# A mixture-of-experts kernel: the 64 odd rows of the down weights are loaded once, and gate and up weights get halves of their own in the load buffer

## The chip, the cores and the metric

One core of a Trainium2 chip. The metric is device time in microseconds (us) of one launch, the median of several runs.

## The reference

The input has 16 sequences of 64 tokens, 1024 tokens of width 512. Three residual blocks follow each other, each on a layer norm of the tokens: cross attention to a context, self attention with 16 heads, and a mixture of experts. In the last, every token chooses 4 of 32 experts, and it also goes through a smaller expert that two large experts share:

```python
def _moe(x2d, Wg, Wu, Wd, cw):
    g = jnp.einsum('th,ehi->eti', x2d, Wg)
    u = jnp.einsum('th,ehi->eti', x2d, Wu)
    a = jax.nn.silu(g) * u * cw.T[:, :, None]
    return jnp.einsum('eti,eih->th', a, Wd)
large = _moe(x, Wg, Wu, Wd, cw_large)      # 32 experts, inner width 192
small = _moe(x, cWg, cWu, cWd, cw_small)   # 16 experts, inner width 128
return (large + SMALL_SCALE * small)       # added to the tokens
```

All arrays are float32. The gate and up matrices of an expert are 512 x 192, its down matrix is 192 x 512.

## The kernel before

The first part (0 to about 245 us of the profiled span) goes through eight tiles of 128 tokens: both attentions, the gate, and the four choices of every token, which POOL scatters into lists of tokens per expert in DRAM (`scatter`, L576). After it the experts begin.

Each expert handles up to CAP = 208 of its tokens, whose rows POOL gathers by the list (`gather_rows`, L612) and PE transposes. Every float32 operand of the large matmuls is split into a high part of the type fp32r and a low part, the rest: ACT writes the high part with a copy, DVE the low part with a subtraction (`lo`, L1444). A product is then three matmuls, high x high, high x low and low x high.

The inner width of 192 is 128 + 64. The gate and up weights stand side by side in `gu[n]` as 384 columns, that is three blocks of 128: all but the last 64 gate columns; those 64 and the first 64 up columns; the other 128 up columns. The down weights stand in `dn[n]` as two blocks of 128 rows. Block 0 has the rows 64 to 191. Block 1 has the rows 0 to 63 twice, once in partitions 0 to 63 and once in 64 to 127. It meets an activation tile `aT` whose high tile carries in its block 1 the high part of 64 activations in partitions 64 to 127 and their low part in 0 to 63 (L1484). So one matmul over 128 rows gives high x high and low x high of the odd 64 rows, and a second one, with `dn_lo`, gives high x low (and low x low).

The raw weights are loaded by SP into what were the attention's weight buffers: `raw_gu` (L212) of the gate and up weights, where both lie in one row of 384 for each of four chunks, `raw_d` (L213) of the down weights, and `raw_c` and `raw_cd` for the small experts. Buffers alternate between even and odd experts; a small expert is handled with the even one of its two (`first_of_pair`).

The order of the work is written out by hand, one `step(x)` for each engine:

- PE, step x: transposes the rows of expert x+1 (`turn_rows`), `gate_up(x)` (36 matmuls, L913), `down(x-1)` (8 matmuls, or 16 where the expert has more than 128 tokens, L951), and for an even x the small expert's `pair_gate_up` (24 matmuls, L925).
- ACT, step x: `rows_hi(x+1)`, `gu_hi(x+1)` with `raw_c` for an even x+1, `silu(x)`, `d_hi(x)` with `raw_cd` for an even x, `a_hi(x)`, `y_out(x-1)`, then `pair_silu` and `pair_a_hi` for an even x.
- DVE, step x: the low parts in the same order: `rows_lo(x+1)`, `gu_lo(x+1)`, `multiply(x)`, `d_lo(x)`, `a_lo(x)`, `y_out(x-1)`, `pair_multiply` and `pair_a_lo`.
- SP, step x: the list of x+3, `load_gu(x+2)` once `gu_lo(x)` is done, `load_d(x+1)` once `d_lo(x-1)` is done, and the list again for `back`.
- POOL, step x: the gather for x+3, then `add_rows(x-1)`, two indirect DMAs that add rows to the output in DRAM. Each pair of adds waits until all earlier adds have landed.

`gate_up(x)` may begin a block once DVE has multiplied that block of x-1 (L1461, L1464), as it writes the same PSUM bank.

After the last expert a block c of 128 overflow tokens is handled in plain float32, once always and more often only where an expert has more tokens than 208: its weights are loaded by `load_weights_c` into the raw buffers of even experts, and it uses these without a split (`gate_up_c` L973, `down_c` L986). Its add is the last work of the kernel.

Of the kernel before, what the change touches and what calls it, by code (L numbers as in the profile page):

```python
# [23 lines left out]
P = 128  # L24
CREDIT = 2
DMA = 16
# [22 lines left out]
def perceiver_moe(nc, x, ctx_in, mask, w_q, w_k, w_v, w_o, gate_w, Wg, Wu, Wd, cWg, cWu, cWd, out):  # L49
    B, S, D = x.shape  # L50
    M = ctx_in.shape[1]
    E, _, FI = Wg.shape
    CI = cWg.shape[2]
    NC = D // P
# [6 lines left out]
    F2 = FI - P  # L61
# [20 lines left out]
    with ExitStack() as stack:  # L82
        def sb(name, shape, dt=F32):
            return stack.enter_context(nc.sbuf_tensor(name, shape, dt))

        def sem(name):
            return stack.enter_context(nc.semaphore(name))

        def flat(t):
            return t[:, :, :].rearrange("p a b -> p (a b)")  # L90
# [24 lines left out]
        wT = {n: sb(f"{n}T", [P, NC, D]) for n in ("wq", "wk", "wv", "wo")}  # L115
# [15 lines left out]
        xn1T = sb("xn1T", [P, NC, P])  # L131
# [40 lines left out]
        zrow = sb("zrow", [P, D])  # L172
# [25 lines left out]
        pool_chain = sem("pool_chain")  # L198
# [10 lines left out]
        meta = sb("meta", [P, E])  # L209


        raw_gu = [flat(wT[n])[:, 0:2 * NC * FI].rearrange("p (c i) -> p c i", c=NC) for n in ("wq", "wk")]  # L212
        raw_d = [flat(wT["wv"])[:, n * 2 * D:(n + 1) * 2 * D].rearrange("p (k d) -> p k d", k=2) for n in range(2)]  # L213
        raw_c = flat(wT["wo"])[:, 0:2 * NC * CI].rearrange("p (s c i) -> p s c i", s=2, c=NC)
        raw_cd = flat(wT["wo"])[:, 2 * NC * CI:2 * NC * CI + D]

        gu = [[sb(f"gu_{part}{n}", [P, NC, 2 * FI], F32R) for part in ("hi", "lo")] for n in range(2)]
        dn = [[sb(f"dn_{part}{n}", [P, 2, D], F32R) for part in ("hi", "lo")] for n in range(2)]
# [8 lines left out]
        act_a = probs_buf[:, H * S:H * S + 4 * CAP].rearrange("p (k n) -> p k n", k=4)  # L227
# [3 lines left out]
        g_bank = [xb, pair[:, 0, :], pair[:, 1, :]]  # L231
        pair_bank = [pair[:, 1, 0:2 * CAP], vl[:, 0:2 * CAP]]
        y_bank = [qo, ko]
# [5 lines left out]
        d_loaded = [sem("d_loaded0"), sem("d_loaded1")]  # L239
# [25 lines left out]
        sv = {n: sem(n) for n in sc_names}  # L265
# [98 lines left out]
        def spread(ap, dim, n):  # L364

            shape = list(ap.shape)
            return ap.unsqueeze(dim).broadcast_to(shape[:dim] + [n] + shape[dim:])

        def chunks(ap, n):
            return ap.rearrange("p (c n) -> p c n", n=n)  # L370

        @block.sync
        def _(sp):
# [64 lines left out]
            def load_gu(x, dst, q):  # L438

                for s, w in ((0, Wg), (1, Wu)):  # L440
                    sp.dma_start(dst[:, :, s * FI:(s + 1) * FI], w[bass.ds(x, 1)].rearrange("o (p c) i -> (o p) c i", c=NC)).then_inc(q, DMA)

            def load_d(x, dst, q):
                w = Wd[bass.ds(x, 1)].rearrange("o i d -> (o i) d")
                sp.dma_start(dst[:, 0, :], w[FI - P:FI, :]).then_inc(q, DMA)
                for half in range(2):
                    sp.dma_start(dst[half * F2:(half + 1) * F2, 1, :], w[0:F2, :]).then_inc(q, DMA)

            def load_c(x, q):
                for s, w in ((0, cWg), (1, cWu)):  # L450
# [14 lines left out]

            sp.wait_ge(sig["o_done"], T + CREDIT)
            load_gu(0, raw_gu[0], gu_loaded[0])
            load_c(0, c_loaded)
            load_d(0, raw_d[0], d_loaded[0])
            load_cd(0, cd_loaded)  # L470
            load_gu(1, raw_gu[1], gu_loaded[1])
            sp.wait_ge(lists_ready, 1)
            for m in range(3):
# [55 lines left out]
        def _(pool):  # L529
            def power(n, col, t):  # L530
                pool.wait_ge(sig[f"{n}_var"], t + 1 + CREDIT)
                nc.gpsimd.tensor_tensor(rstd[:, col:col + 1], vare[:, col:col + 1], neghalf[:, :],  # L532
                                        ALU.pow).then_inc(sig[f"{n}_rstd"], 1)
# [37 lines left out]
                nc.gpsimd.dma_start(mark_dram[1 + n], zrow[0:DMA, 0:1]).then_inc(added, DMA)  # L571

            power("ln2", 1, 0)
            pool.wait_ge(list_zeroed, DMA)

            def scatter(x):  # L576
# [98 lines left out]
        def _(pe):  # L675
# [297 lines left out]
            def gate_up_c(k):  # L973

                pe.wait_ge(sv["c_xT_done"], k + 1)
                pe.wait_ge(sv["c_w_loaded"], (k + 1) * (8 * DMA))
                for j in range(3):
                    for s in range(1 if j == 1 else 2):
                        for c in range(NC):
                            o = 2 * P if j else s * P  # L980
                            lhsT = raw_gu[0][:, c, o:o + P] if j < 2 else raw_c[:, s, c, :]
                            last = nc.tensor.matmul(g_bank[j][:, s * P:(s + 1) * P], lhsT, xn1T[:, c, :],
                                                    start=(c == 0), stop=(c == NC - 1))
                last.then_inc(sv["c_gu_done"], 1)

            def down_c(k):  # L986

                pe.wait_ge(sv["c_mul_done"], k + 1)
                for j in range(3):
                    rhs = raw_d[0][:, j, :] if j < 2 else raw_cd  # L990
                    last = nc.tensor.matmul(y_bank[0][:, :], act_a[:, j, 0:P], rhs, start=(j == 0), stop=(j == 2))
                last.then_inc(sv["c_y_full"], 1)

            experts(pe, step)
# [14 lines left out]
        def _(act):  # L1009
            for n in "xexp_done qT_done kT_done vsb_done sexp0_done sexp1_done lexp_done".split():  # L1010
                act.sem_inc(sig[n], CREDIT)
            copy = nc.scalar.copy

            def cp(t, name, mode, dst, *after, n=NC):

                b, m = fill_of(t, name, mode)
                act.wait_ge(tp_full[b], m + 1)
                for s, v in after:
                    act.wait_ge(s, v)
                copy(dst, chunks(tp[b], P)[:, 0:n, :]).then_inc(tp_copied[b], 1)  # L1020

            def cp_ctx(t, y, mode, dc):
                cp(t, f"ctx{dc}", mode, chunks(ctxT[:, dc, :], P), (sig["xs_done"], y.t + CREDIT))
# [4 lines left out]
            def cp_w(name, *chunk):  # L1028
                for dc in chunk:
                    cp(0, f"{name}{dc}", "cross", chunks(wT[name][:, dc, :], P))  # L1030
# [74 lines left out]

            def gu_hi(x):
                act.wait_ge(gu_loaded[x.par], (x.half + 1) * (2 * DMA))
                last = copy(gu[x.par][0][:, :, :], raw_gu[x.par])
                if x.first_of_pair:
                    act.wait_ge(c_loaded, (x.half + 1) * (2 * DMA))  # L1110
                    last = copy(cgu[x.pair_par][0][:, :, :, :], raw_c)  # L1111
                last.then_inc(sg["whi_done"], 1)
# [16 lines left out]
                                     ACT.Silu).then_inc(sg["pair_silu_done"], 1)  # L1129

            def d_hi(x):
                act.wait_ge(d_loaded[x.par], (x.half + 1) * (3 * DMA))
                act.wait_ge(sg["y0_full"], x.e - 1 + CREDIT)
                act.wait_ge(sg["y1_full"], x.e - 1 + CREDIT)
                last = copy(dn[x.par][0][:, :, :], raw_d[x.par])
                if x.first_of_pair:
                    act.wait_ge(cd_loaded, (x.half + 1) * DMA)
                    last = copy(cdn[x.pair_par][0][:, :], raw_cd)  # L1138
                last.then_inc(sg["dhi_done"], 1)
# [44 lines left out]
        def _(dve):  # L1184
# [5 lines left out]
            class Chain:  # L1190

                base, k = 0, 0
# [248 lines left out]
            def plain(ap):  # L1441
                return ap.bitcast(F32)

            def lo(parts, src, dst_of=lambda t: t[:]):  # L1444
                return v.tensor_tensor(dst_of(parts[1]), src, plain(dst_of(parts[0])), ALU.subtract)  # L1445
# [4 lines left out]

            def gu_lo(x):
                dve.wait_ge(sg["whi_done"], x.e + 1 + CREDIT)
                last = lo(gu[x.par], raw_gu[x.par], lambda t: t[:, :, :])
                if x.first_of_pair:
                    last = lo(cgu[x.pair_par], raw_c, lambda t: t[:, :, :, :])
                last.then_inc(sg["wlo_done"], 1)
# [16 lines left out]

            def d_lo(x):
                dve.wait_ge(sg["dhi_done"], x.e + 1 + CREDIT)
                last = lo(dn[x.par], raw_d[x.par], lambda t: t[:, :, :])
                if x.first_of_pair:
                    last = lo(cdn[x.pair_par], raw_cd, lambda t: t[:, :])
                last.then_inc(sg["dlo_done"], 1)
# [93 lines left out]
```

## Time and profile before

| | us |
|---|---|
| median of 3 runs | 625.09 |
| lowest and highest run | 622.81, 628.08 |
| the profiled execution: its time | 624.8 |
| the profiled execution: span of its instructions | 622.7 |
| busy in the span: PE | 557.6 (90%) |
| busy: DVE | 409.6 (66%) |
| busy: ACT | 293.1 (47%) |
| busy: POOL | 250.6 (40%) |

The profile is of one execution. Its span runs from the first to the last instruction. PE is the matrix engine, PEld its weight load, DVE the vector engine, ACT the scalar engine, POOL the engine that issues the indirect DMAs, SP the one that issues the plain ones. A line L913 is line 913 of the kernel. An engine that is busy 90% on average may still be idle in whole stages, so the stages are read one by one. The granted clock of PE is given as a share of the full 2.4 GHz.

### The profile page before, as it was taken

The numbers are of one execution on the slowest core, as the hardware profiler recorded it, in microseconds if no ns is written. First come the engines' busy times: TensorE is split into PE (matmuls) and PEld (weight loads), VectorE is DVE, ScalarE is ACT, GpSimd is POOL, SyncE is SP. The second block draws the span as 40 slices with busy tenths as digits, with TensorE's granted clock in tenths as the row PEclk, the third lists the DMA queues.
The fourth block names the chain that finished last, engine by engine and source line by source line (L and its number), as shares of the span: only waits on it lengthen the run. The fifth ranks groups of instructions, "written<-read, shape, count | busy, mean of one in ns | idle before, by whom it ended". The sixth has DMA issues, their size and how long they took to land.

```text
span 622.7 us, 13871 instructions
## 1 busy us (share of the span) xinstructions
PE 557.6 (90%) x4734; PEld 479.6 (77%) x4735; DVE 409.6 (66%) x818; ACT 293.1 (47%) x487; POOL 250.6 (40%) x211
## 2 busy tenths in 40 slices
PE   3799999999999995129999999999999999999991
PEld 3585877868687673129899999999899988999880
DVE  2436567767677667665886668558877688775831
ACT  1333333323242311216677557555776667765530
POOL 5000002122121212542466655565656675666442
PEclk9999999999999999558999999999999999999997
DMA  9810321303121000746787997798788998889552
GB/s 246 226 64 19 104 79 45 121 2 120 42 79 52 2 35 18 203 126 171 209 209 206 233 280 183 184 240 239 201 220 204 253 229 223 207 206 255 141 102 28
DMA packets 94961, 93.56 MB, mean 150 GB/s; under 512 B 30589, under 2 KB 64381, under 8 KB 94928
## 3 DMA queue, kind: packets, MB, share of 16 engines
q1 hardware_dynamic: 81232, 76.26, 42.9%
q0 software_dynamic: 13696, 16.85, 14.3%
q8 instruction: 21, 0.34, 0.2%
q14 instruction: 12, 0.10, 0.1%
HBM read 85.66 MB, written 18.40 MB: 167 GB/s over the span
## 4 chain that ended last, share of the span: by engine, by line
PE 75%; DMA 8%; DVE 5%; issue 4%; ACT 4%; POOL 2%; SPq 1%; ACTq 0%; POOLq 0%; DVEq 0%
PE bank L951 12%; PE bank L913 11%; PE bank L746 9%; PE tpair L688 6%; PE bank L715 6%; PE bank L925 5%; PE pair L925 5%; PE pair L913 5%; PE bank L776 4%; DMA out_dram<-ctx_sb,back 3%; DMA xn<-in_L_attn_w_k_dram 2%; PE bank L738 2%; PE pair L765 2%; PE bank L729 2%; PE tpair L887 2%
## 5 line engine op out<-in xcount | busy, mean ns | idle before, releaser
L622 POOL DMA_INDIRECT out_dram<-ctx_sb,back x64 | 123.8, 1934 | 116.2 <-DMA out_dram<-ctx_sb,back 55.0
L609 POOL DMA_INDIRECT ctx_sb<-xn_scratch,idx x64 | 70.3, 1099 | 35.2 <-issue 25.7
L532 POOL TENSOR_TENSOR rstd<-vare,neghalf 128x1 f32<-128x1 f32 x24 | 13.4, 559 | 161.1 <-DVE vare L1204 160.8
L913 PE MATMUL bank<-xT_hi,gu_hi 128*128 128x208 f32 x256 | 73.6, 288 | 4.5 <-DVE probs_buf L1461 4.5
L913 PE MATMUL bank<-xT_hi,gu_lo 128*128 128x208 f32 x256 | 71.3, 279 | 0.0
L913 PE MATMUL bank<-xT_lo,gu_hi 128*128 128x208 f32 x256 | 71.3, 278 | 0.0
L913 PEld LDWEIGHTS bank<-xT_hi,gu_hi 128*128 128x128 f32 x256 | 50.2, 196 | 5.4 <-DVE probs_buf L1461 4.4
L583 POOL DMA_INDIRECT list_scratch<-entry,slot x32 | 32.7, 1023 | 48.7 <-issue 22.6
L913 PEld LDWEIGHTS bank<-xT_lo,gu_hi 128*128 128x128 f32 x256 | 50.3, 196 | 0.0
L913 PEld LDWEIGHTS bank<-xT_hi,gu_lo 128*128 128x128 f32 x256 | 50.3, 196 | 0.0
L887 PE MATMUL tpair<-ident,ctx_sb 128*128 128x128 f32 x128 | 27.7, 283 | 20.0 <-DMA ctx_sb<-xn_scratch,idx 20.0
L1445 DVE TENSOR_TENSOR gu_lo<-wqT,gu_hi 128x1536 fp32r<-128x1536 f32 x16 | 28.2, 1763 | 19.6 <-ACT cgu_hi L1111 19.4
L1445 DVE TENSOR_TENSOR dn_lo<-wvT,dn_hi 128x1024 fp32r<-128x1024 f32 x32 | 39.1, 1222 | 1.3 <-ACT cdn_hi L1138 0.7
L1128 ACT ACTIVATE probs_buf<-pair 128x416 f32<-128x416 f32 x16 | 8.3, 517 | 66.6 <-PE bank L925 66.6
L951 PE MATMUL bank<-dn_hi,aT_hi 128*128 128x512 f32 x98 | 39.0, 398 | 0.6 <-DVE aT_lo L1445 0.6
L1445 DVE TENSOR_TENSOR xT_lo<-tpair,xT_hi 128x832 fp32r<-128x832 f32 x32 | 32.6, 1019 | 8.9 <-ACT xT_hi L1104 8.9
L951 PE MATMUL bank<-dn_lo,aT_hi 128*128 128x512 f32 x98 | 38.4, 391 | 0.0
L1470 DVE SCALAR_TENSOR_TENSOR probs_buf<-probs_buf,bank 128x416 f32<-128x416 f32 x16 | 9.4, 587 | 43.4 <-ACT probs_buf L1128 43.4
L1104 ACT CAST xT_hi<-tpair 128x832 fp32r<-128x832 f32 x32 | 27.1, 847 | 19.0 <-PE tpair L888 18.8
L913 PE MATMUL pair<-xT_hi,gu_hi 128*128 128x208 f32 x128 | 35.1, 274 | 0.0
L913 PE MATMUL pair<-xT_hi,gu_lo 128*128 128x208 f32 x128 | 35.1, 274 | 0.0
L913 PE MATMUL pair<-xT_lo,gu_hi 128*128 128x208 f32 x128 | 35.1, 274 | 0.0
(227 smaller groups left out, 1539.8 us busy)
## 6 DMA issues: line engine op xcount, KB each, us to landing
wvT<-in_L_ffn_Wd_dram SPq DMA_DIRECT2D x33, 256.0 KB, 6.1
wvT<-in_L_ffn_Wd_dram SPq DMA_DIRECT2D x66, 128.0 KB, 6.5
ctx_sb<-in_ctx_dram SPq DMA_DIRECT2D x8, 1024.0 KB, 5.3
wqT<-in_L_ffn_Wg_dram SPq DMA_DIRECT2D x17, 384.0 KB, 3.8
wqT<-in_L_ffn_Wu_dram SPq DMA_DIRECT2D x17, 384.0 KB, 4.6
wkT<-in_L_ffn_Wg_dram SPq DMA_DIRECT2D x16, 384.0 KB
wkT<-in_L_ffn_Wu_dram SPq DMA_DIRECT2D x16, 384.0 KB
woT<-in_L_ffn_cWg_dram SPq DMA_DIRECT2D x17, 256.0 KB, 4.9
```

What stands on the lines that cost most here:

```text
L583: nc.gpsimd.indirect_dma_start(list_dram, bass.IndirectOffsetOnAxis(ap=slot[:, x.par, k:k + 1], axis=0), entry[:, x.par, k, :], None).then ...
L609: return nc.gpsimd.indirect_dma_start(dst, None, xn_dram, bass.IndirectOffsetOnAxis(ap=at, axis=0), bounds_check=B * S - 1, oob_is_err=False)
L622: return nc.gpsimd.indirect_dma_start(of, bass.IndirectOffsetOnAxis(ap=at, axis=0), src, None, bounds_check=B * S - 1, oob_is_err=False, c ...
L688: last = nc.tensor.transpose(dst, src, ident[0:size, 0:size])
L715: last = nc.tensor.matmul(dst, lhsT[:, c, :], rhs[:, c, :], start=(c == 0), stop=(c == NC - 1))
L746: last = nc.tensor.matmul(dst[:, ec * P:(ec + 1) * P], wT[w][:, dc, ec * P:(ec + 1) * P], xn2T[:, dc, :], start=(dc == 0), stop=(dc == NC ...
L887: nc.tensor.transpose(rows_ps[:, c, 0:P], xg[x.par][:, 0, c * P:(c + 1) * P], ident[:, :])
L913: last = nc.tensor.matmul(dst, lhsT(pw, c), xT[px][:, c, x.par, :], start=(c == 0 and n == 0), stop=(c == NC - 1 and n == 2))
L925: last = nc.tensor.matmul(pair_bank[s], cw[pw][:, s, c, :], xT[px][:, c, :, :].rearrange("p a n -> p (a n)"), start=(c == 0 and n == 0), s ...
L951: last = nc.tensor.matmul(y_bank[blk][:, :], lhsT, rhs, start=(n == 0), stop=(n == len(terms) - 1))
L1104: copy(xT[0][:, :, x.par, :], rows_ps[:, :, 0:CAP]).then_inc(sg["xhi_done"], 1)
L1445: return v.tensor_tensor(dst_of(parts[1]), src, plain(dst_of(parts[0])), ALU.subtract)
```

## The change

The gate weights of an expert get one half of `raw_gu`, the up weights the other, where before each partition held four rows of 192 gate and 192 up values in turns. Each partition of one load is then 768 values on end (3072 bytes) and was four runs of 192 (768 bytes). The copies to `gu` bring the parts to the same places as before through a view of the target (`gate_and_up`).

The rows 0 to 63 of the down weights are loaded only once, to partitions 64 to 127 of block 1. ACT makes the high part of both halves of that block from them, in three copies where there was one. DVE subtracts block 0 and the upper half of block 1 on their own. The lower half of block 1 in `dn_lo` is zero from the start: POOL writes it once, early in the attention part. Block c reads its weights from the new places.

```diff
-        raw_gu = [... "p (c i) -> p c i", c=NC) for n in ("wq", "wk")]
+        raw_gu = [... "p (s c i) -> p s c i", s=2, c=NC) for n in ("wq", "wk")]
+        def gate_and_up(t):
+            return t[:, :, :].rearrange("p c (s i) -> p s c i", s=2)
 def load_gu:
-                    sp.dma_start(dst[:, :, s * FI:(s + 1) * FI], ...)
+                    sp.dma_start(dst[:, s, :, :], ...)
 def load_d:
                 sp.dma_start(dst[:, 0, :], w[FI - P:FI, :]).then_inc(q, DMA)
-                for half in range(2):
-                    sp.dma_start(dst[half * F2:(half + 1) * F2, 1, :], w[0:F2, :]).then_inc(q, DMA)
+                sp.dma_start(dst[F2:P, 1, :], w[0:F2, :]).then_inc(q, DMA)
 POOL, behind the second norm of tile 0:
+            for n in range(2):
+                nc.gpsimd.tensor_copy(dn[n][1][0:F2, 1, :], zrow[0:F2, :]).then_inc(pool_chain, 1)
+            pool.wait_ge(pool_chain, 17)
             pool.wait_ge(list_zeroed, DMA)
 def gate_up_c:
-                            o = 2 * P if j else s * P
-                            lhsT = raw_gu[0][:, c, o:o + P] if j < 2 else raw_c[:, s, c, :]
-                            last = nc.tensor.matmul(g_bank[j][:, s * P:(s + 1) * P], lhsT, xn1T[:, c, :], ...)
+                            dst, g, u = g_bank[j][:, s * P:(s + 1) * P], raw_gu[0][:, 0, c, :], raw_gu[0][:, 1, c, :]
+                            if j == 0 and s == 1:
+                                pieces = [(dst[0:F2, :], g[:, P:FI]), (dst[F2:P, :], u[:, 0:F2])]
+                            else:
+                                pieces = [(dst, (g[:, 0:P], u[:, F2:FI], raw_c[:, s, c, :])[j])]
+                            for rows, lhsT in pieces:
+                                last = nc.tensor.matmul(rows, lhsT, xn1T[:, c, :], ...)
 def down_c:
-                    last = nc.tensor.matmul(y_bank[0][:, :], act_a[:, j, 0:P], rhs, ...)
+                    rows = slice(F2, P) if j == 1 else slice(0, P)
+                    last = nc.tensor.matmul(y_bank[0][:, :], act_a[rows, j, 0:P], rhs[rows], ...)
 ACT, gu_hi and d_hi:
-                last = copy(gu[x.par][0][:, :, :], raw_gu[x.par])
+                last = copy(gate_and_up(gu[x.par][0]), raw_gu[x.par])
-                last = copy(dn[x.par][0][:, :, :], raw_d[x.par])
+                hi, raw = dn[x.par][0], raw_d[x.par]
+                copy(hi[:, 0, :], raw[:, 0, :])
+                copy(hi[0:F2, 1, :], raw[F2:P, 1, :])
+                last = copy(hi[F2:P, 1, :], raw[F2:P, 1, :])
 DVE, gu_lo and d_lo:
-                last = lo(gu[x.par], raw_gu[x.par], lambda t: t[:, :, :])
+                last = lo(gu[x.par], raw_gu[x.par], gate_and_up)
-                last = lo(dn[x.par], raw_d[x.par], lambda t: t[:, :, :])
+                lo(dn[x.par], raw_d[x.par][:, 0, :], lambda t: t[:, 0, :])
+                last = lo(dn[x.par], raw_d[x.par][F2:P, 1, :], lambda t: t[F2:P, 1, :])
```

The counts that are waited for on the semaphores of the loads go down with the number of loads, from 3 to 2 for an expert and from 8 to 7 for block c.

## Rows read from the trace of the kernel before

**Rows 1.** The page: busy time, share of the span, instructions of each engine.
```profile
PE 557.6 (90%) x4734; PEld 479.6 (77%) x4735; DVE 409.6 (66%) x818; ACT 293.1 (47%) x487; POOL 250.6 (40%) x211
```

**Rows 2.** Stretches: length, busy us (instructions) of PE, PEld, DVE, ACT, POOL; PEclk, DMA share, GB/s.
```profile
245.00:280.00 35.00, 7.32 (x35) 6.44 (x36) 22.18 (x64) 5.15 (x7) 15.75 (x15) 0.52 0.53 151
...
320.00:340.00 20.00, 20.00 (x142) 18.84 (x141) 15.14 (x21) 13.48 (x21) 13.47 (x8) 1.00 0.85 216
...
582.00:623.00 41.00, 27.48 (x166) 23.55 (x165) 14.44 (x24) 10.80 (x21) 16.68 (x10) 0.90 0.45 96
```

**Rows 3.** PE's waits, 240 us to the end: us in total, times, longest us.
```profile
PE bank L913 <- DVE probs_buf L1461: 4.5, 5, 0.9
```

**Rows 4.** Chain of what ended last, 426 to 444 us: start us, us, what.
```profile
434.28 0.53 ACT probs_buf L1128
...
442.02 0.39 DVE probs_buf L1461
```

**Rows 5.** Groups of one shape, 280 to 582 us: busy us, mean ns | idle before, releaser.
```profile
L1445 DVE TENSOR_TENSOR dn_lo<-wvT,dn_hi 128x1024 fp32r<-128x1024 f32 x30 | 36.6, 1221 | 1.1 <-ACT cdn_hi L1138 0.7
L1135 ACT CAST dn_hi<-wvT 128x1024 fp32r<-128x1024 f32 x30 | 31.5, 1051 | 0.7
L1445 DVE TENSOR_TENSOR xT_lo<-tpair,xT_hi 128x832 fp32r<-128x832 f32 x30 | 30.6, 1019 | 7.3 <-ACT xT_hi L1104 7.3
L1445 DVE TENSOR_TENSOR gu_lo<-wqT,gu_hi 128x1536 fp32r<-128x1536 f32 x15 | 26.4, 1763 | 19.4 <-ACT cgu_hi L1111 19.4
L1104 ACT CAST xT_hi<-tpair 128x832 fp32r<-128x832 f32 x31 | 26.3, 847 | 4.4 <-PE tpair L888 4.2
L1108 ACT CAST gu_hi<-wqT 128x1536 fp32r<-128x1536 f32 x15 | 22.2, 1478 | 0.0
L1445 DVE TENSOR_TENSOR cdn_lo<-woT,cdn_hi 128x512 fp32r<-128x512 f32 x15 | 10.3, 684 | 0.0
L1116 ACT ACTIVATE probs_buf<-bank 64x208 f32<-64x208 f32 x30 | 10.3, 342 | 0.3
L1138 ACT CAST cdn_hi<-woT 128x512 fp32r<-128x512 f32 x15 | 9.2, 615 | 0.0
```

**Rows 6.** DVE's wait for the small expert's silu, in total (15 times), and the shortest.
```profile
DVE probs_buf L1470 <- ACT probs_buf L1128: 39.8, 15, 4.1
...
290.82 0.59 DVE L1470 SCALAR_TENSOR_TENSOR probs_buf<-probs_buf,bank 128x416 f32<-128x416 f32 x1 [1.24 <-ACT probs_buf L1128]
```

**Rows 7.** DMA traffic from 252 to 262 us in 40 slices of 0.25 us.
```profile
GB/s 6 0 37 40 58 111 218 353 347 366 363 344 361 374 382 393 372 393 394 369 388 402 385 295 131 156 262 238 262 237 297 352 349 338 332 326 320 338 326 269
```

**Rows 8.** Timeline of POOL, attention part: start us, us, what, idle before.
```profile
4.73 1.27 POOL L560 TENSOR_SCALAR_AFFINE_SELECT lower<-lower 128x1024 bf16<-128x1024 bf16 x1
...
35.17 0.55 POOL L532 TENSOR_TENSOR rstd<-vare,neghalf 128x1 f32<-128x1 f32 x1 [5.35 <-DVE vare L1204]
```

**Rows 9.** Chain of what ended last, between attention and experts.
```profile
252.41 5.97 DMA list_scratch<-entry,slot
...
263.89 2.11 DMA list_scratch<-entry,slot
```

**Rows 10.** The same chain at the end of the experts.
```profile
579.80 0.67 DVE dn_lo L1445
...
586.74 7.86 DMA out_dram<-ctx_sb,back
...
597.47 4.20 DMA out_dram<-ctx_sb,back
```

**Rows 11.** Timeline of the end, block c: PE, DVE and POOL.
```profile
605.34 1.95 PE L982 MATMUL pair<-xn1T,woT 128*128 128x128 f32 x16
...
612.43 0.75 DVE L1532 TENSOR_SCALAR ctx_sb<-bank,idx_c 128x512 f32<-128x512 f32 x1 [3.06 <-DMA out_dram<-ctx_sb,back]
...
615.39 1.55 POOL L622 DMA_INDIRECT out_dram<-ctx_sb,idx_c  x1 [3.65 <-DMA out_dram<-ctx_sb,back]
```

More of the change, by code:

```diff
@@ L209, in perceiver_moe @@
         meta = sb("meta", [P, E])
-        raw_gu = [flat(wT[n])[:, 0:2 * NC * FI].rearrange("p (c i) -> p c i", c=NC) for n in ("wq", "wk")]
+        raw_gu = [flat(wT[n])[:, 0:2 * NC * FI].rearrange("p (s c i) -> p s c i", s=2, c=NC) for n in ("wq", "wk")]
         raw_d = [flat(wT["wv"])[:, n * 2 * D:(n + 1) * 2 * D].rearrange("p (k d) -> p k d", k=2) for n in range(2)]
@@ L440, in load_gu @@
                 for s, w in ((0, Wg), (1, Wu)):
-                    sp.dma_start(dst[:, :, s * FI:(s + 1) * FI], w[bass.ds(x, 1)].rearrange("o (p c) i -> (o p) c i", c=NC)).then_inc(q, DMA)
+                    sp.dma_start(dst[:, s, :, :], w[bass.ds(x, 1)].rearrange("o (p c) i -> (o p) c i", c=NC)).then_inc(q, DMA)
             def load_d(x, dst, q):
@@ L975, in gate_up_c @@
                 pe.wait_ge(sv["c_xT_done"], k + 1)
-                pe.wait_ge(sv["c_w_loaded"], (k + 1) * (8 * DMA))
+                pe.wait_ge(sv["c_w_loaded"], (k + 1) * (7 * DMA))
                 for j in range(3):
@@ L979, in gate_up_c @@
                         for c in range(NC):
-                            o = 2 * P if j else s * P
-                            lhsT = raw_gu[0][:, c, o:o + P] if j < 2 else raw_c[:, s, c, :]
-                            last = nc.tensor.matmul(g_bank[j][:, s * P:(s + 1) * P], lhsT, xn1T[:, c, :],
-                                                    start=(c == 0), stop=(c == NC - 1))
+                            dst, g, u = g_bank[j][:, s * P:(s + 1) * P], raw_gu[0][:, 0, c, :], raw_gu[0][:, 1, c, :]
[4 more added lines that the diff above has]
+                            for rows, lhsT in pieces:
+                                last = nc.tensor.matmul(rows, lhsT, xn1T[:, c, :], start=(c == 0), stop=(c == NC - 1))
                 last.then_inc(sv["c_gu_done"], 1)
@@ L990, in down_c @@
                     rhs = raw_d[0][:, j, :] if j < 2 else raw_cd
-                    last = nc.tensor.matmul(y_bank[0][:, :], act_a[:, j, 0:P], rhs, start=(j == 0), stop=(j == 2))
+                    rows = slice(F2, P) if j == 1 else slice(0, P)
+                    last = nc.tensor.matmul(y_bank[0][:, :], act_a[rows, j, 0:P], rhs[rows], start=(j == 0), stop=(j == 2))
                 last.then_inc(sv["c_y_full"], 1)
@@ L1131, in d_hi @@
             def d_hi(x):
-                act.wait_ge(d_loaded[x.par], (x.half + 1) * (3 * DMA))
+                act.wait_ge(d_loaded[x.par], (x.half + 1) * (2 * DMA))
                 act.wait_ge(sg["y0_full"], x.e - 1 + CREDIT)
                 act.wait_ge(sg["y1_full"], x.e - 1 + CREDIT)
-                last = copy(dn[x.par][0][:, :, :], raw_d[x.par])
+                hi, raw = dn[x.par][0], raw_d[x.par]
+                copy(hi[:, 0, :], raw[:, 0, :])
+                copy(hi[0:F2, 1, :], raw[F2:P, 1, :])
+                last = copy(hi[F2:P, 1, :], raw[F2:P, 1, :])
                 if x.first_of_pair:
```

## The prediction, made before the changed kernel was run

> **What bounds the kernel now.** The page's first part [rows 1] has PE busy for 90% of the span. That is an average over stages, so the table by stretches comes next [rows 2]. In the middle of the experts, 320 to 340 us, PE is busy for all 20.00 us at the full clock, while the DMA engines are at 0.85 of their time: near full, but it is PE that sets the pace. The two ends are otherwise. Between attention and experts (245 to 280 us) PE works 7.32 of 35 us, and at the end (582 to 623 us) 27.48 of 41.
>
> Next PE's waits [rows 3]: among the experts it stands 5 times in all, 4.5 us together, for the multiply L1461. The chain of waits shows what lies before such a stand [rows 4]: ACT's silu of the small expert at 434.28, then ACT's and DVE's splits of the next rows and gate and up weights, and the multiply at 442.02. This chain goes through `gu_hi` and `gu_lo`, not through `d_hi` or `d_lo`, which come in the same order only behind them.
>
> At both ends the chain runs over indirect DMAs: a scatter that takes 5.97 us to land while the first weights are loaded, against 2.11 us for the last one [rows 9], and an add to the output that takes 7.86 us while the weights of block c are loaded, against 4.20 us for the next [rows 10]. These are the places where fewer or larger transfers can be worth something.
>
> **Gate and up, load.** Each partition of a load is one run of 3072 bytes and was four of 768. What that is worth on the DMA engines: the first loads pass in the order gate and up, small gate and up, down, small down, gate and up of expert 1 [rows 7]. By their bytes the first (768 KB) falls on the slices at 344 to 374 GB/s, the following ones with runs of 2048 bytes on those at 369 to 402, the last on those at 320 to 352. I take 345 for runs of 768 bytes, and for 3072, which no row shows, 390, near the top of the 2048-byte slices. An expert's 786 KB then take 2.0 us where they took 2.3: 0.3 us less. The Trainium skill (DMA: Bandwidth & Descriptors, Specifications) puts the smallest transfer at line rate at 512 bytes. By that rule the 768-byte runs lose nothing and this 0.3 us is nought; the slices speak for some loss, but not plainly, as other traffic lies beside them.
>
> **Down, load.** 131 KB and one DMA less for an expert, at 387 GB/s 0.34 us. Together the DMA engines have 0.6 us less to do for an expert. While PE is full that is worth nothing: what hides it is PE itself, and no wait for a weight load stands in the loop. SP issues one DMA less, ahead of the list loads; nobody waits there either.
>
> **Gate and up, splits.** ACT and DVE go through 1536 values with a target in strides of 192. These are on the chain of the stands, so a price per run would count. The nearest rows are the row splits, whose target is in runs of 208 [rows 5]. DVE: 684 ns for 512 values and 1221 for 1024 make 1.05 ns a value plus 147 ns; that gives 1019 for 832 values (read 1019, in runs) and 1758 for 1536 (read 1763, on end). ACT: 615 and 1051 make 0.85 ns plus 179; 832 values would be 887 (read 847, in runs), 1536 would be 1487 (read 1478). So a run costs nothing: 0, with bounds 0 and 0.1 us for each of the five stands, 0.5 us.
>
> **Down, split on ACT.** One copy of 1051 ns becomes three of 512 columns, 615 ns each, be it on 64 or 128 partitions: +0.79 us an expert. The shift from partitions 64 up to 0 up is free by the silu L1116, which has one and takes 342 ns for 208 values where the line above gives 356 [rows 5]. Behind `d_hi` are queued `a_hi`, `y_out` and for even experts `pair_silu`; for ACT's output `d_lo` on DVE waits. **On DVE** 1221 ns become 2 x 684: +0.15 us. So DVE can be up to 0.94 us later at its next waiting place, the multiply of the small expert L1470. It stands there 15 times for 39.8 us, a mean of 2.65 us, as PE's pair matmuls are not yet done; the shortest stand is 1.24 us, at the very first pair [rows 6]. The cover holds everywhere, by 0.3 us at the narrowest. For odd experts `a_hi` waits for the multiply anyway. Cost 0; if the cover went it would be 0.94 us x 32. Only at the end does `d_lo` lie on the chain itself [rows 10]: +0.15 us, once.
>
> **POOL's zeros.** Two copies of 64 x 512 and a wait, behind the second norm of tile 0. No row shows one; the longest plain operation on POOL, 1024 columns, took 1.27 us [rows 8], the norm's 0.55. Two are 1.1 to 2.5 us, and POOL next works at 35.17 after 5.35 us idle: 0. Queued behind is only the norm of tile 1, which is not asked for before that.
>
> **The start of the experts.** The scatter lands at 258.4, just where the first loads have drained (the slices at 131 and 156 GB/s [rows 7]). With 0.3 us and 0.34 us less in front, I take -0.5 us. Bounds: -1.5, if the gathers behind it also gain on the loads of expert 2, and +1.0, if larger pieces hold the scatter up.
>
> **The end.** The add of 7.86 us shares the engines with block c's weights, which lose 0.6 us: -0.5. Block c itself has four more float32 matmuls (the two halves): 16 took 1.8 us from start to start, so +0.45 us. Its row ends at 613.18 (612.43 + 0.75) and its add begins to be issued about 614.6, when the adds before have landed [rows 11]: 1.4 us of room. With the adds 0.5 us earlier and c 0.45 later, 0.45 us of it is left; that caps the gain at 0.9 us. So bounds -0.9 and, if the adds are held up instead, +1.8.
>
> **Sum**, against the profiled execution's own 624.8 us (span 622.7 and 2.1 us around it): -0.5 at the start, +0.15 and -0.5 at the end: 623.95. The median of the runs stands 0.3 above that execution, so I forecast 624.2 us, no change that can be told.
>
> **The rivals.**
>
> *Larger pieces hold up the indirect DMAs.* If a POOL piece waits for one SP piece in turn on its engine, that wait goes from 36 ns (768 bytes at a sixteenth of 345 GB/s) to 126 ns (3072 at a sixteenth of 390). The four scatter DMAs of 128 rows are 32 pieces on each of 16 engines: +2.9 us at the start; the two adds of 208 rows are 13: +1.2 at the end. 624.2 + 1.0 + 4.1 = 629.3. For it: both DMAs do take far longer beside loads. Against it: much of what they meet are 2048-byte pieces now and after. The Trainium skill (DMA: Bandwidth & Descriptors, Queues, rings and completion order) has each engine go round between the queues by packets of several descriptors; with that, this wait grows with the bytes of a packet, not of one piece.
>
> *ACT's longer down split comes through* (slower). Place: `d_hi`, before `pair_silu`. It decides once ACT and DVE lose more than the 1.24 to 4.1 us they now stand in even steps, as where the copies on 64 partitions or with a shift cost twice as much. Full price 0.94 x 32 = 30 us, 654; where it eats only half the experts, the odd ones being free by `a_hi`'s wait, 639. Against it: all rows of the splits lie on one line.
>
> *The contention goes* (faster). If the adds and the scatter landed as without loads, 3.7 us (7.86 - 4.20) and 3.9 us (5.97 - 2.11) go: 617 us. Against it: 90% of the bytes of the loads stay.
>
> *The run stays 768 bytes in the DMA*, as it is still written in four rows: then 0.3 us at each end is not gained, 624.7. Against it: the small gate load, in the same form, moves in 2048-byte runs by its speed.
>
> **Chances.** Forecast 0.70; larger pieces 0.12 (624.2 to 629.3); down split 0.06; contention gone 0.06; run unchanged 0.06. About 1%, 6.2 us, is what a measurement of this kernel can tell from no change. The terms alone, from the median of 625.1 with +0.15, reach from 622.9 (-1.5, -0.9) to 628.6 (+1.0, +1.8, +0.5). The three runs lie up to 2.3 us below and 3.0 above their median, so the range is 620.8 to 628.6. Faster by over 1%: 0.06; within 1%: 0.87; slower: 0.07 (the down split and the far end of the larger pieces).
>
> **What would show it.** In the profile after: `dn_hi` as three groups at about 615 ns, x32 each; `dn_lo` as two at 684; `gu_hi` and `gu_lo` unchanged within 20 ns; DVE's stands at L1470 shorter by 0.5 to 0.9 each but still 15; PE's stands before L913 still about five with 4 to 5 us; packets under 2 KB fewer by 33,792 (33 sets of gate and up weights of 1,024 runs); the scatter and the first add about 0.5 us shorter. The prediction is wrong if PE's stands grow beyond 10 us, if the last add is issued after block c's row and not after the adds, or if the middle, 320 to 560 us, takes another time than before.

## The result, and the profile after

The changed kernel takes 629.07 us (median of 22 runs, 624.44 to 633.49), the kernel before 624.61 us in the 22 runs beside them (622.16 to 628.08). The ratio is 1.0061, 95% interval 1.0041 to 1.0082: 4.5 us slower, clear of noise, and 0.5 us above the top of the forecast range. It is under 1%, which was forecast as "no change"; the forecast of 624.2 us missed it by 4.9 us and had the sign of both ends wrong.

The page of the changed kernel (busy time, then DMA packets and queue q1, the loads by SP):

```profile
PE 559.8 (89%) x4742; PEld 479.8 (76%) x4743; DVE 417.0 (66%) x850; ACT 318.2 (51%) x551; POOL 258.4 (41%) x213
...
DMA packets 66979, 89.24 MB, mean 142 GB/s; under 512 B 30062, under 2 KB 30062, under 8 KB 66945
...
q1 hardware_dynamic: 53248, 71.93, 37.5%
```

The change does what it says. No packet between 512 bytes and 2 KB is left, 4.3 MB fewer are moved, and ACT works 25 us more [rows 1]. The groups of one shape among the experts (280 to 582 us; mean ns | idle before):

```profile
L1457 DVE TENSOR_TENSOR gu_lo<-wqT,gu_hi 128x1536 fp32r<-128x1536 f32 x15 | 26.4, 1759 | 19.4 <-ACT cgu_hi L1120 19.4
L1117 ACT CAST gu_hi<-wqT 128x1536 fp32r<-128x1536 f32 x15 | 22.2, 1477 | 0.0
L1457 DVE TENSOR_TENSOR dn_lo<-wvT,dn_hi 128x512 fp32r<-128x512 f32 x30 | 20.6, 688 | 12.8 <-ACT cdn_hi L1150 12.8
L1145 ACT CAST dn_hi<-wvT 128x512 fp32r<-128x512 f32 x30 | 18.7, 622 | 0.7
L1146 ACT CAST dn_hi<-wvT 64x512 fp32r<-64x512 f32 x30 | 18.6, 619 | 0.3
L1147 ACT CAST dn_hi<-wvT 64x512 fp32r<-64x512 f32 x30 | 18.5, 618 | 0.4
```

`gu_hi` and `gu_lo` cost what they cost before [rows 5]; the strides are free. The three copies cost 619 to 622 ns each, on 64 partitions as on 128.

The same stretches as in [rows 2], then two short ones in block c (last three columns: PEclk, DMA share, GB/s):

```profile
245.00:280.00 35.00, 5.53 (x28) 4.56 (x27) 22.83 (x64) 4.30 (x6) 15.64 (x15) 0.55 0.46 141
320.00:340.00 20.00, 20.00 (x143) 18.84 (x142) 15.54 (x23) 15.02 (x25) 13.26 (x9) 1.00 0.74 207
582.00:623.00 41.00, 32.74 (x194) 26.08 (x193) 17.27 (x31) 14.62 (x28) 16.57 (x10) 0.89 0.40 89
612.00:616.00 4.00, 2.89 (x4) 0.80 (x4) 0.87 (x3) 0.04 (x1) 0.74 (x1) 0.71 0.42 66
616.00:620.00 4.00, 2.60 (x3) 0.50 (x2) 0.75 (x1) 0.00 (x0) 0.00 (x0) 0.50 0.00 0
```

In the middle PE is full as before, and the DMA engines fell from 0.85 to 0.74 of their time for nothing. PE's work between attention and experts begins later, and at the end it is busy longer, partly at the half clock (0.50, 1.2 GHz).

One profile is one execution, so all profiles were cut at the same events of the timeline: DVE's list slots of tile 6 (the attention part ends), ACT's copy of expert 1's gathered rows, its silu of the first and of the last small expert, the last add, the end. Mean us of each part, from 4 profiles of the kernel before and 3 of the changed one:

| | attention | to expert 1's rows | to first silu | to last silu | to last add | to the end |
|---|---|---|---|---|---|---|
| before | 247.95 | 31.75 | 10.05 | 302.08 | 24.03 | 7.33 |
| changed | 249.25 | 32.70 | 10.66 | 302.07 | 26.32 | 7.26 |
| spread before | 246.4 to 249.0 | 31.6 to 31.8 | 9.5 to 10.9 | 301.7 to 303.1 | 23.4 to 25.4 | 7.2 to 7.4 |
| spread changed | 247.6 to 251.8 | 32.3 to 32.9 | 10.4 to 10.9 | 302.0 to 302.1 | 26.1 to 26.6 | 7.1 to 7.5 |

Two parts stand clear of their spread: the way to expert 1's rows (+0.95) and the end (+2.3). The 300 us in the middle did not move. The six differences add up to 5.1 us, where the medians are 4.5 us apart. The attention part (+1.3) and the way to the first silu (+0.6) are the rest of it; there the two kernels' spreads overlap.

**The start.** Of the chain of waits between attention and experts, the scatter and the gather of expert 1:

```profile
253.29 6.09 DMA list_scratch<-entry,slot
...
274.33 5.12 DMA ctx_sb<-xn_scratch,idx
```

The scatter takes 6.09 us (5.97 before [rows 9]), no gain. The gather of expert 1, which the prediction did not price by itself, takes 5.12 us; in the kernel before it took 3.98, 3.98, 3.98 and 4.12 us, in the three profiles of the changed one 5.12, 4.99 and 5.05. PE waits for it.

**The end.** Timelines of ACT, DVE and PE at the last expert, changed kernel (idle before in brackets):

```profile
597.99 0.62 ACT L1145 CAST dn_hi<-wvT 128x512 fp32r<-128x512 f32 x1
598.62 0.62 ACT L1146 CAST dn_hi<-wvT 64x512 fp32r<-64x512 f32 x1
599.26 0.62 ACT L1147 CAST dn_hi<-wvT 64x512 fp32r<-64x512 f32 x1
...
599.91 1.40 DVE L1457 TENSOR_TENSOR dn_lo<-wvT,dn_hi 128x512 fp32r<-128x512 f32 x2 [1.06 <-ACT dn_hi L1147]
...
602.15 0.50 PE L956 MATMUL bank<-dn_hi,aT_hi 128*128 128x512 f32 x1 [1.63 <-DVE aT_lo L1457]
...
613.11 3.49 PE L1000 MATMUL bank<-wvT,probs_buf 128*128 128x512 f32 x4 [2.23 <-DVE probs_buf L1537]
616.53 2.07 PE L1000 MATMUL bank<-woT,probs_buf 128*128 128x512 f32 x2
```

The same two waits in the kernel before:

```profile
596.82 1.22 DVE L1445 TENSOR_TENSOR dn_lo<-wvT,dn_hi 128x1024 fp32r<-128x1024 f32 x1 [0.23 <-ACT dn_hi L1135]
...
598.89 0.50 PE L951 MATMUL bank<-dn_hi,aT_hi 128*128 128x512 f32 x1 [0.62 <-DVE aT_lo L1445]
```

Behind the last expert no `pair_gate_up` follows that would cover ACT. Already before, DVE waited 0.23 us there for `d_hi`, so what ACT takes longer goes through to PE: the wait ahead of the last down matmuls grows from 0.62 to 1.63 us. Block c comes after them on PE, and its down matmuls met the half clock. The chain of waits at the end shows the new order:

```profile
605.55 2.87 DMA out_dram<-ctx_sb,back
...
611.32 3.79 DMA out_dram<-ctx_sb,back
615.11 3.59 issue
618.70 0.76 DVE ctx_sb L1545
...
620.34 1.55 POOL out_dram L627
```

The adds are in at 615.11, then POOL waits 3.6 us for block c's row. So the adds did get faster (the second add of the last pair is issued 17.1, 17.0 and 17.3 us after the last silu, against 18.3, 18.6, 20.5 and 18.1 before), but the gain ends in front of a row that is later than they are.

### The profile page after: what moved, and what is told of

It is laid out like the page before. It is cut to its first block, busy times and chain, and to the rows that moved or that the text cites. A ratio compares the mean times of both kernels' runs of the same rounds, so it can differ in the third digit from the quotient of the medians.

```text
span 627.4 us, 13909 instructions
## 1 busy us (share of the span) xinstructions
PE 559.8 (89%) x4742; PEld 479.8 (76%) x4743; DVE 417.0 (66%) x850; ACT 318.2 (51%) x551; POOL 258.4 (41%) x213
## 4 chain that ended last, share of the span: by engine, by line
PE 76%; DMA 6%; DVE 5%; issue 5%; ACT 4%; POOL 2%; SPq 1%; ACTq 0%; POOLq 0%; DVEq 0%
PE bank L918 12%; PE bank L956 12%; PE bank L751 9%; PE tpair L693 6%; PE bank L720 6%; PE bank L930 5%; PE pair L930 5%; PE pair L918 5%; PE bank L781 4%; PE bank L743 2%; DMA xn<-in_L_attn_w_k_dram 2%; PE pair L770 2%; PE bank L734 2%; PE tpair L892 2%; PE bank L800 1%
## 5 line engine op out<-in xcount | busy, mean ns | idle before, releaser
L627 POOL DMA_INDIRECT out_dram<-ctx_sb,back x64 | 126.1, 1970 | 109.0 <-issue 69.9
L614 POOL DMA_INDIRECT ctx_sb<-xn_scratch,idx x64 | 74.2, 1159 | 36.2 <-issue 22.5
L1457 DVE TENSOR_TENSOR dn_lo<-wvT,dn_hi 128x512 fp32r<-128x512 f32 x64 | 44.1, 689 | 15.0 <-ACT cdn_hi L1150 13.5
L892 PE MATMUL tpair<-ident,ctx_sb 128*128 128x128 f32 x128 | 27.7, 283 | 21.1 <-DMA ctx_sb<-xn_scratch,idx 21.1
L1113 ACT CAST xT_hi<-tpair 128x832 fp32r<-128x832 f32 x32 | 27.1, 847 | 21.8 <-PE tpair L893 21.6
L892 PEld LDWEIGHTS tpair<-ident,ctx_sb 128*128 128x128 f32 x128 | 18.7, 146 | 22.2 <-issue 16.6
```

Source lines behind the costliest of these rows:

```text
L614: return nc.gpsimd.indirect_dma_start(dst, None, xn_dram, bass.IndirectOffsetOnAxis(ap=at, axis=0), bounds_check=B * S - 1, oob_is_err=False)
L627: return nc.gpsimd.indirect_dma_start(of, bass.IndirectOffsetOnAxis(ap=at, axis=0), src, None, bounds_check=B * S - 1, oob_is_err=False, c ...
L892: nc.tensor.transpose(rows_ps[:, c, 0:P], xg[x.par][:, 0, c * P:(c + 1) * P], ident[:, :])
L1113: copy(xT[0][:, :, x.par, :], rows_ps[:, :, 0:CAP]).then_inc(sg["xhi_done"], 1)
```

## The experiments

Each kernel is an edit of the changed kernel or of the one before. Where a median is set beside the full change, that is 629.07 us.

**One half of the change each.** `gu_only` takes back all of the down half, `down_only` takes back the layout of `raw_gu`:

```diff
 gu_only:
-                sp.dma_start(dst[F2:P, 1, :], w[0:F2, :])
+                for half in range(2):
+                    sp.dma_start(dst[half * F2:(half + 1) * F2, 1, :], w[0:F2, :])
-                copy(hi[:, 0, :], raw[:, 0, :])
-                copy(hi[0:F2, 1, :], raw[F2:P, 1, :])
-                last = copy(hi[F2:P, 1, :], raw[F2:P, 1, :])
+                last = copy(dn[x.par][0][:, :, :], raw_d[x.par])
...
```

> Only the gate and up half of the change: the new raw_gu layout with 3072-byte runs, the down weights as before. Theory A (the loss is the longer down split, which at the first pair and above all at the last expert is not covered, and the PE clock that falls in block c behind it): 624.6 us plus or minus 0.7, PE's wait ahead of the last down at 0.6 us, block c at full clock. Theory B (larger DMA pieces hold up the indirect DMAs): 628 to 629, with the second gather at the start taking over 5 us.

> Only the down half of the change: one load of the 64 odd rows, three ACT copies, two DVE subtractions, POOL's zeros; gate and up with 768-byte runs as before. Theory A: 628 to 629 like the full change, PE's wait ahead of the last down 1.6 us (0.6 before), block c's down matmuls at half clock. Theory B: 624 to 625.

Measured: `gu_only` 626.09 us, ratio 1.0038 (1.0006 to 1.007); `down_only` 625.39 us, ratio 1.0021 (0.9994 to 1.0047). Neither theory held as a whole: each half costs something (the interval of `down_only` just takes in 1), and the two losses, 0.38 and 0.21%, add up to nearly the 0.61% of the full change. The chain of waits gives the gather of expert 1 in `gu_only`:

```profile
273.76 4.85 DMA ctx_sb<-xn_scratch,idx
```

and in `down_only`:

```profile
273.48 3.92 DMA ctx_sb<-xn_scratch,idx
```

So the late gather belongs to the layout. The uncovered `d_hi` belongs to the down half: in `down_only` DVE waits 1.06 us for it at the last expert, in `gu_only` 0.23, and PE's wait is 1.63 and 0.68 us. The clock did not go by theory A: block c's down matmuls ran at full clock in the profile of `down_only` (3.3 us) and partly at half clock in that of `gu_only` (4.2 us). From the last silu to block c's down matmuls it is 17.5 us before, 17.9 in `gu_only`, 18.5 in `down_only` and 18.8 with both.

**Keep PE busy in block c.** 20 matmuls that nobody reads, between block c's gate/up and down matmuls:

```diff
             gate_up_c(0)
+            for n in range(20):
+                nc.tensor.matmul(tp[1][:, 0:P], ident[:, :], ident[:, :], start=True, stop=True)
```

> The full change plus 20 float32 matmuls of 128 x 128 that nobody reads, between block c's gate/up and down matmuls, where PE would wait 2.2 us for ACT and DVE. They take 2.2 us at the full clock. If the fall of the clock there is what makes block c's down matmuls take 5.6 instead of 2.8 us: 626.3 us (629.1 less 2.8), with the clock at 1.00 to the end of block c. If the clock is not the matter, or is lost before: 629 to 631.

Measured: 628.94 us. This one tells little: the 20 matmuls took 4.6 us, twice what was meant, as each shows as two in the trace. The clock held at 1.00, block c's down matmuls took 3.2 us in place of 5.6, but began 2.1 us later.

**The last down split early:**

```diff
 ACT (and DVE alike with d_lo and multiply):
-                silu(x)
-                d_hi(x)
+                if x.ahead(1) is None:
+                    d_hi(x)
+                    silu(x)
+                else:
+                    silu(x)
+                    d_hi(x)
```

> The full change, but for the last expert alone the down split (ACT and DVE) is done ahead of silu and multiply, where both engines wait for PE. Theory A: PE's wait ahead of the last down falls from 1.6 to 0.6 us or less, and the clock holds through block c: 625 to 626 us. If only the wait goes and the clock falls still: 628. Theory B: unchanged, 629.

Measured: 628.50 us, PE's wait 0.97 us. That is nearest to the second branch of the expectation: 0.66 us of the wait goes (it does not fall to 0.6), and the clock falls still. Its down matmuls of block c in the timeline:

```profile
611.29 3.86 PE L1000 MATMUL bank<-wvT,probs_buf 128*128 128x512 f32 x4 [2.23 <-DVE probs_buf L1545]
615.08 2.07 PE L1000 MATMUL bank<-woT,probs_buf 128*128 128x512 f32 x2
```

and the stretch, at a clock of 0.50:

```profile
612.00:616.00 4.00, 4.00 (x5) 1.00 (x4) 0.00 (x0) 0.00 (x0) 0.00 (x0) 0.50 0.05 9
```

**Both, with 10 matmuls:**

> The full change, the last expert's down split ahead of silu and multiply, and 10 unread matmuls (2.2 us at full clock; 20 took 4.5 us) between block c's gate/up and down matmuls. If block c's late row, made of the uncovered down split (0.7 us) and of the down matmuls at half clock (2.7 us), is what sets the end: its row ends 22 us after the last small expert's silu begins (25.2 in the full change, 21.2 before), time 626 us for 629. If something else sets the end: no gain over the 628.5 of the early split alone.

Measured: 624.73 us, ratio 1.0014 (0.998 to 1.0047), 3.8 us below the early split alone (the kernel before stood at 624.20 us beside that one and at 624.81 beside this). Timeline of PE:

```profile
611.71 2.40 PE L1008 MATMUL tpair<-ident 128*128 128x128 f32 x20
614.11 2.15 PE L1000 MATMUL bank<-wvT,probs_buf 128*128 128x512 f32 x4
616.19 1.13 PE L1000 MATMUL bank<-woT,probs_buf 128*128 128x512 f32 x2
```

The stretch with its clock, 1.00:

```profile
612.00:616.00 4.00, 4.00 (x23) 2.51 (x22) 0.86 (x3) 1.00 (x4) 1.45 (x2) 1.00 0.61 77
```

PE no longer stands still for 2.2 us, the clock stays at 1.00, and the six matmuls take 3.2 us where they took 5.9. Block c's row begins 21.5 us after the last silu (24.1 with the early split alone). So block c's late row sets the end, and the half clock is the larger part of it.

**Hold the loads back for the gather:**

```diff
                 if nxt2 is not None:
+                    if isinstance(x.e, int) and x.e == 0:
+                        sp.wait_ge(gathered[1], 2 * DMA)
                     sp.wait_ge(sg["wlo_done"], x.e + 1 + CREDIT)
                     load_gu(nxt2.e, raw_gu[x.par], gu_loaded[x.par])
```

> The full change plus one wait: SP issues the loads of expert 2's gate and up weights only when the gathered rows of expert 1 have landed. Theory A2 (the 3072-byte runs are issued sooner, 0.34 us a DMA for 0.55, and fill the DMA engines ahead of the gather of expert 1, which lands after 5.1 us for 4.0): the gather lands in 2 to 3 us, the first gate matmuls of expert 0 begin 2 to 3 us sooner, 626.5 to 627 us for 629. If that gather is slow for another reason, it stays at 4.7 to 6 us and the time at 629. The end of the kernel stays as in the full change.

Measured: 626.06 us, ratio 1.001 (0.9977 to 1.0044). In the timeline SP's first load of expert 2 now stands behind the gather, and PE's transposes of expert 1 wait for DVE, no longer for the gather:

```profile
272.27 0.97 POOL L616 DMA_INDIRECT ctx_sb<-xn_scratch,idx  x1 [0.30 <-issue]
...
274.44 0.34 SPq L444 DMA_DIRECT2D wqT<-in_L_ffn_Wg_dram  x1
...
275.23 0.44 PE L894 MATMUL tpair<-ident,ctx_sb 128*128 128x128 f32 x1 [2.09 <-DVE xT_lo L1459]
```

From the end of the attention part to expert 1's rows it is 30.5 us, 2.2 less than with the full change and 1.3 less than before.

**Is it the size of the pieces, or the speed of issue?** Two tiny DMAs slow SP down among expert 2's loads:

```diff
                     sp.dma_start(dst[:, s, :, :], ...).then_inc(q, DMA)
+                    if isinstance(x, int) and x == 2:
+                        sp.dma_start(stage_g[16 * s:16 * s + 16, 0:64], gate_w[16 * s:16 * s + 16, 0:64]).then_inc(tiny, DMA)
```

> The full change plus one tiny DMA (256 bytes on each of 16 partitions, not used by the kernel) behind each of the two loads of expert 2's gate and up weights, so that SP needs about as long to issue expert 2's loads as before the change. If the gather of expert 1 is late because the 3072-byte loads are issued faster: it lands in about 4.0 us again and the time is 1 us below the full change, 628. If it is the size of the pieces themselves: the gather stays at 4.7 to 6 us, the time at 629.

Measured: 624.53 us, ratio 1.0005 (0.9972 to 1.0038). SP's issues in the timeline:

```profile
273.85 0.34 SPq L446 DMA_DIRECT2D wqT<-in_L_ffn_Wg_dram  x1
274.24 0.43 SPq L448 DMA_DIRECT2D stage_g<-in_L_ffn_gate_w_dram  x1
274.71 0.42 SPq L446 DMA_DIRECT2D wqT<-in_L_ffn_Wu_dram  x1
```

The gather of expert 1 in the chain of waits:

```profile
273.89 4.26 DMA ctx_sb<-xn_scratch,idx
```

The pieces are as large as in the full change, and the gather is back near 4.0 us. So it is the pace of issue: the two loads of gate and up weights, 128 runs each, take SP 0.34 and 0.43 us to issue, in 512 runs each they took 0.55 and 0.63, and the loads get ahead of the gather. The Trainium skill (DMA: Bandwidth & Descriptors, Queues, rings and completion order) has the engines change between queues by packets and not by single pieces; no run here separates the two, so the 0.1 to 0.3 us that the size of the pieces can still be charged with speaks neither for that nor against it.

The time is 3.9 us below that of the full change measured beside it (628.38 us), more than the 1 us that was expected, and the gather explains 0.8. The rest is at the end. PE stands there as in the full change, for 1.63 and 2.23 us, and yet its clock stays at 1.00:

```profile
599.77 0.50 PE L961 MATMUL bank<-dn_hi,aT_hi 128*128 128x512 f32 x1 [1.63 <-DVE aT_lo L1462]
...
610.73 2.15 PE L1005 MATMUL bank<-wvT,probs_buf 128*128 128x512 f32 x4 [2.23 <-DVE probs_buf L1542]
612.80 1.12 PE L1005 MATMUL bank<-woT,probs_buf 128*128 128x512 f32 x2
```

and the stretch:

```profile
612.00:616.00 4.00, 1.93 (x4) 0.34 (x3) 0.75 (x1) 0.00 (x0) 0.33 (x1) 1.00 0.04 9
```

Block c's row begins 22.1 us after the last silu (24.4 to 24.9 with the full change), the last add 23.8 (26.3): 2.5 us. That was so in most of its runs, it seems: the granted clock, averaged over the whole run, is 0.965 or more in 8 of its 10 runs, among them the profiled one, and in 2 of the 32 runs of the full change. The average does not say where in the run the clock fell, so this is a sign and not shown. What is shown is that the half clock does not follow from the two stands alone. Why two tiny DMAs, over 300 us earlier, should leave it out is open.

**All three remedies, on the full change and on the down half alone:**

> Full change, early down split, 10 unread matmuls and SP's wait for the gather. If the losses at the start and at the end are all that the change costs and they add up: 629 less 2.3 less 3.0, 623.5 to 624 us, level with before or under it. If the middle of the experts has a loss of its own: 626 or more.

> The kernel before with SP's wait for the gather and the 10 unread matmuls, no part of the change. The gather there took 4.0 us beside the loads and should take 2 to 3: 1 to 1.5 us less; the matmuls are worth nothing, as the adds set the end before: 623 to 623.5 us for 624.4. If it gains as much as the full change does from the same wait (over 2 us), the change is not what makes the gather slow.

> Only the down half of the change, with the three remedies (SP's wait for the gather, last down split early, 10 unread matmuls). With the loads held back, the gate and up layout has no contention left to make worse, so if it is worth anything it is the shorter loads at the end: this kernel 623.5 to 624.5 us, the full change with the three remedies 0 to 0.5 below it. If the layout costs in some other place, this one is 1 us faster.

> The full change with the three remedies once more, beside down_three. 623.5 us as in its first run; ratio to before 0.996 to 0.999. If the first was chance: 625.

| | median us | ratio to before | interval |
|---|---|---|---|
| full change, three remedies | 623.49 | 0.9976 | 0.9946 to 1.0007 |
| the same again | 622.16 | 0.9982 | 0.9953 to 1.0012 |
| down half alone, three remedies | 622.51 | 0.997 | 0.9941 to 0.9999 |
| before, wait and 10 matmuls | 624.27 | 1.0003 | 0.9971 to 1.0036 |

With the gather and the end mended nothing of the loss is left, the first branch of the expectation, so no loss in the middle shows. The layout is worth nothing that can be told (622.16 and 622.51, measured side by side). For the kernel before the wait gains 1.3 us in its part (30.5 for 31.75), less than the 2.2 of the full change, but no time: its last pair of adds came 21.1 us after the last silu in that profile, for 18.1 to 20.5. Of the three kernels with the change, the intervals of two take in 1, and that of the third ends at 0.9999: none is clearly faster than the kernel before.

**More profiles of the same two kernels:**

> The full change itself once more, for a second profile. Gather of expert 1 at about 5 us, down matmuls of block c begin 18.8 us after the last small expert's silu begins; the clock in block c and in the first 40 us may stand at 1.00 or 0.50 by chance. 628 to 629 us.

> The kernel before, unchanged, for a further profile. If the end of the attention part varies by chance (clock dips in the first 40 us or near 245 us): anywhere from 245 to 252 us. Second gather 4.0 us in either case, block c's row about 20.4 us after the last small expert's silu, or up to 3 us later if its down matmuls too can meet the half clock.

> The full change, for a third profile: second gather 4.9 to 5.2 us, block c's down matmuls begin 18.8 us after the last small expert's silu; its row 22 us after it if the clock holds, 24.5 if not; attention part ends between 245 and 252 us if that is chance.

`before_b` and `before_c` had the same expectation as `before_a`. Measured: `after_again` 628.38 us; single times of 622.25, 628.28, 625.49 us for the kernel before and 628.9 for the changed one. They carry the table above. Block c in `before_a`, clock 0.66:

```profile
608.00:612.00 4.00, 3.16 (x5) 0.86 (x3) 0.74 (x1) 0.00 (x0) 1.14 (x1) 0.66 0.55 76
```

So the kernel before too meets the half clock in block c: its row begins 20.4, 22.1, 22.0 and 22.0 us after the last silu. In two of the four profiles the last add waits for that row, in two for the adds. In the three of the changed kernel it is 24.4, 24.7 and 24.9 us, and always the row. The attention part ends at 246.4 to 249.0 us before and at 245.2 to 251.8 in the thirteen profiles with some part of the change, with clock dips between 20 and 36 us in some profiles of either. The three that end it after 251 us, `after_again`, `warm` and `early_warm10`, are just those where the clock also falls for some us between 236 and 244 us, which it does in no profile without the change. The mean over the thirteen is 248.3 us and over the five without the change 248.0, so most of the 1.3 us in the table comes from the one profile at 251.8. Whether the change makes such falls more frequent is not shown.

## Why the prediction was wrong, point by point

- **What bounds the kernel, and the middle.** Right: 302.08 and 302.07 us. The DMA engines' relief was worth nothing there, and PE's stands before the multiply are 5, 4.8 us.
- **Gate and up, load.** The 3072-byte runs move at 381 to 430 GB/s (the slices of expert 1's load below), mostly above the 390 taken, against 320 to 352 for 768 bytes [rows 7]; expert 0's load, at 307 to 393 with a gap, is less clear. By the Trainium skill (DMA: Bandwidth & Descriptors, Specifications) 768 bytes are already at line rate; the trace differs. The queue of SP's loads bears the difference out. It moves the same 76.26 MB in the kernel before (span 622.7 us) and in `gu_only` (624.2 us), and the last column is the share of the span that its packets took:

```profile
q1 hardware_dynamic: 81232, 76.26, 42.9%
...
q1 hardware_dynamic: 55888, 76.26, 40.7%
```

That is 13 us less for 33 sets of weights, 0.4 us a set where 0.3 was forecast. The term was right, and worth nothing, as was said for the middle. Slices of 0.25 us from 252 to 262 us, changed kernel; expert 1's load is the run from 430 to 381:

```profile
GB/s 0 90 111 111 123 184 393 307 320 123 209 307 295 361 385 373 404 378 386 410 418 386 403 337 156 188 262 283 283 311 430 393 406 393 393 381 197 135 0 4
```

- **Gate and up, splits.** Right: 0.
- **Down, split on ACT.** The mechanism and the middle's cover were right, the size was not: the price was taken from durations, 0.79 us. In a row the three copies start every 0.63 to 0.64 us, while one of 1024 columns let the next begin after 0.95: +0.95 us. At the first pair the cover of 1.24 us was used up (ACT's silu at 292.16, DVE's multiply at 293.14, 0.35 later than before relative to it), and DVE's stands at L1470 (L1482 in the changed kernel) shrank by 1.2 us each (39.8 us in 15 to 21.5 in 14, and one of 0.4), not by 0.5 to 0.9.
- **The same step failed in one place outright: the last expert.** "The cover holds everywhere" was read from the 15 stands at L1470. Odd experts were taken as free, since `a_hi` waits for the multiply; but at the last expert the split of the down weights is itself on the way to PE. The sum has only `d_lo`'s +0.15 us there, measured is +1.0 us (PE's wait 1.63 for 0.62).
- **The start: wrong sign.** Forecast -0.5, measured +0.95. The bound for "larger pieces hold the scatter up" had the size, not the place or the mechanism: the scatter did not move (6.09 for 5.97), the gather of expert 1 did, and by the pace of SP's issues. SP's issue time was not costed as something that can hurt when it shrinks.
- **The end: wrong sign.** Forecast -0.35 with `d_lo`, measured +2.3. The adds' gain was there (about 1.7 us in the mean, more than the 0.5 taken). But the 1.4 us of room for block c was one profile's; two of four profiles of the same kernel have none. In the changed kernel the last add waits for the row each time, which the prediction had named as a sign of being wrong. The row begins 3.0 us later after the last silu (a mean of 24.7 for 21.6). At the full clock on both sides it is 1.7 us (22.1 in `slow_issue`, 20.4 in the profile of [rows 11]): the uncovered split 1.0; block c's extra gate and up matmuls 0.3 (all of them take 3.0 us from the first start to the last group's, for 2.7); and 0.4 for its down matmuls, 3.3 us for 2.9 in each kernel with the down half, which the prediction had at nothing. The 0.45 for the extra matmuls came from a slip: the 16 records in 1.8 us are eight matmuls, two records each, so the same price would have given 0.9, twice what was taken. The other 1.3 us is the half clock: the down matmuls met it for a part of their time in three of four profiles before, and for nearly all of it in all three after. The prediction did not think of it there, and how much of it the change causes is open.
- **POOL's zeros.** Right: 1.35 us for the two, and 4.05 us idle behind them.
- **The rivals.** "Larger pieces" gave 629.3 and was given 0.12: its figure came out by luck, its mechanism did not. "Down split comes through" was right in its place only at the last expert. It was put at 639 to 654 because it was priced for the loop alone.
- **The range.** Its top is the largest sum of the terms, 628.6 us. The spread of the runs, 3.0 us up, was not added to it, while at the lower end 2.3 us was taken off; 622.9 less 2.3 is 620.6, not 620.8.

## What to carry to other kernels

A step that is covered in a loop has to be priced again in its first and last iteration, where the work that covers it is missing. Slack that is read from one profile, against an event that varies (DMA landings, the clock), is not slack: take it from several profiles, or keep it as a bound. And fewer runs in a load can mean that it is issued sooner, here 0.34 us for 0.55: ask which small transfer was quick only because the large ones were issued slowly.

## What the runs showed of the hardware

- ACT's copy of 512 columns takes 0.62 us on 64 partitions as on 128, and three in a row start 0.635 us apart; one copy of 1024 columns holds ACT for 0.95.
- SP issues the two loads of an expert's gate and up weights, 128 runs of 3072 bytes each, in 0.34 and 0.43 us; as 512 runs of 768 bytes, the same bytes, they took 0.55 and 0.63.
- PE's six down matmuls of block c take 2.9 us at the full clock in the kernel before and 3.2 to 3.3 in those with the down half, and 5.6 to 6.1 mostly at the half clock. In front of them PE had stood for 2.2 us, and with the down half also for 1.0 to 1.6 us some ten us earlier. With the 2.2 us filled by 10 short matmuls they ran at the full clock in all five profiles that had them, and with 20 in the one. Unfilled, they did so in three of twelve: `before`, `down_only` and `slow_issue`.
